# Three products with one adjacency: the second layer's two products as one merged product, then turned to node order

### What is the reference?

```python
deg = jnp.maximum((adj != 0).astype(jnp.float32).sum(-1), 1.0) ** (-0.5)
h = jnp.maximum(_layernorm(x, axis=-1), 0.0)
y = h                                   # adj: 8192 x 8192, x and y: 8192 x 64, W[k]: 128 x 64
for k in range(2):
    agg = adj @ y
    y = jnp.tanh(jnp.concatenate([agg, y], axis=1) @ W[k])
x = x + y
h = jnp.maximum(_layernorm(x, axis=-1), 0.0)
sub = h - deg[..., None] * (adj @ h)
return x + jnp.maximum(sub @ L1_W + L1_b, 0.0)
```

### Which lines change?

The two products of the second layer become one: the weights lie side by side in `w1`, and two matmuls, each over one half of the partitions and with 128 output rows, write `turned` and `prod`. ScalarE copies the neighbour part to `feat_t` and the self part to `partial`. `x1_turn` then turns the neighbour part to node order with four transposes. The own block is streamed after the second block of the next row (in row 1 still after the first), and VectorE adds its sums to `partial` in place of a copy on ScalarE. For the last row, block (7, 5) is streamed in two passes, as (7, 6) was already, and the last tanh reads a VectorE sum.

```diff
         minus_half = sb("minus_half", [P, NB * KT])
         w0 = sb("w0", [P, 2, P])
-        w1 = sb("w1", [P, P + F])
+        w1 = sb("w1", [P, P])
         w3 = sb("w3", [P, P])
-        w0a, w0x, w1a, w1x = w0[:, 0], w0[:, 1], w1[:, 0:P], w1[:, P:P + F]
+        w0a, w0x = w0[:, 0], w0[:, 1]
         bias = sb("bias", [P, F])
...

             def x1_products(row):
+
                 if row == 0:
                     pe.wait_ge(w1_in, 4 * 16)
-                pair = banks[row % 3]
                 pe.wait_ge(act_ready, row + 1)
                 pe.wait_ge(cat_kept, 2 * NB + row)
-                nc.tensor.matmul(pair[1][0:F, :], w1x[F:P], act_t[F:P, :], start=(row == 0), stop=False,
-                                 skip_group_check=True)
-                nc.tensor.matmul(pair[0][F:P, :], w1x[0:F], act_t[0:F, :], start=(row == 0), stop=False,
-                                 skip_group_check=True)
-                to_nodes(act_t, w1a)
+                pe.wait_ge(self_kept, NB + 2 * row)
+                nc.tensor.matmul(turned[:, :], w1[0:F, :], act_t[0:F, :], start=True, stop=True, skip_group_check=True)
+                nc.tensor.matmul(prod[:, :], w1[F:P, :], act_t[F:P, :], start=True, stop=True,
+                                 skip_group_check=True).then_inc(prod_done, 1)
+
+            def x1_turn(row):
+                pe.wait_ge(feat_kept, NB + 2 * row + 2)
+                pe.wait_ge(self_kept, NB + 2 * row + 1)
+                turn(feat_t)

             def own_part(row):
                 pe.wait_ge(cat_kept, 2 * NB + row + 1)
-                stream((0, row, row), second(banks[row % 3]))
+                stream((0, row, row), second(banks[row % 3], row == 0))
                 owned[row] = pairs[0]

             def x2_turn(r):
                 pe.wait_ge(act_ready, 2 * NB - r)
                 if r == LAST:
-                    pe.wait_ge(half_ready, 1)
+                    pe.wait_ge(cat_kept, 3 * NB)
                 turn(act_t)
...
                     if fresh and r > 2:
                         pe.wait_ge(agg2_kept, 2 * (r - 2))
-                    if col >= r or (r, col) == (LAST, LAST - 1):
+                    if col >= r or (r, col) in ((LAST, LAST - 2), (LAST, LAST - 1)):
                         emit = first(pair, fresh)
                     elif (r, col) == (1, 0):
                         emit = apart(pair, True)
                     else:
                         emit = both(pair, fresh)
                     if i == 0:
-                        stream((0, r, col), emit, {2: lambda: x1_products(row - 1)})
+                        between = {2: lambda: x1_products(row - 1)}
+                        if row == 1:
+                            between[3] = lambda: x1_turn(0)
+                        stream((0, r, col), emit, between)
+                        if row == 1:
+                            own_part(0)
+                    elif i == 1 and row > 1:
+                        stream((0, r, col), emit, {1: lambda: x1_turn(row - 1)})
                         own_part(row - 1)
                     else:
                         stream((0, r, col), emit)
                 swept[row] = pairs[0]

-            stream((0, LAST, LAST - 1), second(banks[LAST % 3]), {2: lambda: x1_products(LAST)})
+            stream((0, LAST, LAST - 2), second(banks[LAST % 3]), {2: lambda: x1_products(LAST)})
+            stream((0, LAST, LAST - 1), second(banks[LAST % 3]), {1: lambda: x1_turn(LAST)})
             own_part(LAST)
...
                                             ALU.add).then_inc(pre_ready, 1)

+            def keep_agg2(row):
+                dve.wait_ge(pair_read, owned[row])
+                dve.wait_ge(self_kept, NB + 2 * row + 2)
+                for half in range(2):
+                    lo, hi = (1 - half) * F, (2 - half) * F
+                    nc.vector.tensor_tensor(partial[lo:hi, row, :], banks[row % 3][half][lo:hi, :],
+                                            partial[lo:hi, row, :], ALU.add).then_inc(agg2_kept, 1)
+
             def x2_sum(r):
-                dve.wait_ge(pair_read, summed[r])
+                dve.wait_ge(pair_read, owned[LAST] if r == LAST else summed[r])
                 dve.wait_ge(norm_step, 6 * (NB + LAST - r))
-                dve.wait_ge(agg2_kept, 2 * (r + 1))
+                if r < LAST:
+                    dve.wait_ge(agg2_kept, 2 * (r + 1))
+                else:
+                    dve.wait_ge(self_kept, NB + 2 * NB)
                 for half in range(2):
...
                 y = by_half(xres[:, r * GW:(r + 1) * GW])
                 x2 = by_half(turned[:, :])
-                dve.wait_ge(turned_done, NB + 2 * q + 1)
+                dve.wait_ge(turned_done, 2 * NB + 2 * q + 1)
                 for half in range(2):
...
             x1_sum(0)
             for row in range(1, NB):
-                for r, col in row_blocks(row, NB):
+                for i, (r, col) in enumerate(row_blocks(row, NB)):
+                    if i == 2:
+                        keep_agg2(row - 1)
                     if is_counted((0, r, col)):
                         count((0, r, col))
                 x1_sum(row)

+            x2_sum(LAST)
             count((1, LAST - 1, LAST))
...
                 lo, hi = half * F, (half + 1) * F
                 act.dma_start(w0[lo:hi, :, lo:hi], w0_d.rearrange("(t f) g -> f t g", f=F)).then_inc(w0_in, 16)
-            act.wait_ge(blank_made, 2)
             for half in range(2):
                 lo, hi = half * F, (half + 1) * F
                 act.dma_start(w1[lo:hi, lo:hi], w1_d[0:F, :]).then_inc(w1_in, 16)
-                act.dma_start(w1[lo:hi, P:P + F], w1_d[F:P, :]).then_inc(w1_in, 16)
-            act.wait_ge(blank_made, 3)
+                act.dma_start(w1[lo:hi, F - lo:P - lo], w1_d[F:P, :]).then_inc(w1_in, 16)
+            act.wait_ge(blank_made, 2)
             for half in range(2):
...
                 nc.scalar.activation(act_t[:, :], pre[:, :], ACT.Tanh).then_inc(act_ready, 1)
                 act.wait_ge(prod_done, NB + row + 1)
-                keep_cat(row, F)
-                act.wait_ge(pair_read, owned[row])
-                if row < LAST:
-                    for half in range(2):
-                        lo, hi = (1 - half) * F, (2 - half) * F
-                        nc.scalar.copy(partial[lo:hi, row, :], banks[row % 3][half][lo:hi, :]).then_inc(agg2_kept, 1)
+                if row > 0:
+                    act.wait_ge(turned_done, NB + row)
+                nc.scalar.copy(feat_t[0:F, :], turned[0:F, :]).then_inc(feat_kept, 1)
+                nc.scalar.copy(partial[F:P, row, :], turned[F:P, :]).then_inc(self_kept, 1)
+                nc.scalar.copy(feat_t[F:P, :], prod[F:P, :]).then_inc(feat_kept, 1)
+                nc.scalar.copy(partial[0:F, row, :], prod[0:F, :]).then_inc(self_kept, 1)
+                act.wait_ge(turned_done, NB + row + 1)
+                nc.scalar.copy(cat_part(row, F), by_tile(turned)).then_inc(cat_kept, 1)

...
                 q = LAST - r
                 cast_tally(r)
-                if r == LAST:
-                    nc.scalar.activation(act_t[F:P, :], acc[r % 2][0][F:P, :], ACT.Tanh).then_inc(half_ready, 1)
-                    nc.scalar.activation(act_t[0:F, :], acc[r % 2][1][0:F, :], ACT.Tanh).then_inc(act_ready, 1)
-                else:
-                    act.wait_ge(pre_ready, 2 * NB + 2 * q)
-                    act.wait_ge(turned_done, NB + 2 * q)
-                    nc.scalar.activation(act_t[:, :], pre[:, :], ACT.Tanh).then_inc(act_ready, 1)
+                act.wait_ge(pre_ready, 2 * NB + 2 * q + 2)
+                act.wait_ge(turned_done, 2 * NB + 2 * q)
+                nc.scalar.activation(act_t[:, :], pre[:, :], ACT.Tanh).then_inc(act_ready, 1)
+                if r < LAST:
                     for half in range(2):
...
```

More of the change, by code:

```diff
@@ L168, in gnn_program @@
         act_ready = sem("act_ready")
-        half_ready = sem("half_ready")
         agg2_kept = sem("agg2_kept")
@@ L331, in g2_product @@
                     pe.wait_ge(w3_in, 2 * 16)
-                pe.wait_ge(feat_kept, 2 * NB - r)
+                pe.wait_ge(feat_kept, 4 * NB - r)
                 if r < LAST:
@@ L508, in norm_last @@
                 if i > 0:
-                    dve.wait_ge(turned_done, i if i <= NB else 2 * i - NB)
+                    dve.wait_ge(turned_done, i if i < NB else 2 * i)
                 nc.vector.scalar_tensor_tensor(out=by_tile(node), in0=by_tile(centred), scalar=0.0,
@@ L576, in finish @@
             def finish(r):
-                dve.wait_ge(turned_done, 3 * NB + r + 1)
+                dve.wait_ge(turned_done, 4 * NB + r + 1)
                 if r > 0:
@@ L610, in _ @@
             nc.vector.memset(w0[:, :, :], 0.0).then_inc(blank_made, 1)
-            nc.vector.memset(w1[:, :], 0.0).then_inc(blank_made, 1)
             nc.vector.memset(w3[:, :], 0.0).then_inc(blank_made, 1)
@@ L686, in keep_feats @@
             def keep_feats(i):
```

(2 more changed lines are left out.)

### What does the profiler show before the change?

How to read it: one execution, slowest core, us unless ns; L and a number is a source line. 1 busy time by engine, 2 the same in 40 slices (tenths; PEclk the granted TensorE clock), 3 DMA queues, 4 the chain that set the end, 5 groups by cost and what they waited for, 6 DMA issues and landing times.

```text
span 1424.0 us, 12094 instructions
## 1 busy us (share of the span) xinstructions
PE 1402.0 (98%) x4944; PEld 554.7 (39%) x4944; DVE 756.4 (53%) x755; ACT 70.9 (5%) x118; POOL 37.6 (3%) x25
## 2 busy tenths in 40 slices
PE   6999999999999999999999999999999999999998
PEld 3433333433433343444433443434434443333333
DVE  5222533635915657829934663936826924644234
ACT  2200000000000000000001001000000000000000
POOL 2100000000000000000000000000000000000020
PEclk9999999999999999999999999999999999999999
DMA  9999999999979987957956999999999989999998
GB/s 367 420 421 421 421 422 421 422 419 423 421 294 415 396 369 306 421 217 324 383 210 253 421 400 372 388 346 423 356 366 422 397 323 423 421 422 420 400 422 339
DMA packets 77143, 542.07 MB, mean 381 GB/s; under 512 B 9376, under 2 KB 9632, under 8 KB 11552
## 3 DMA queue, kind: packets, MB, share of 16 engines
q1 hardware_dynamic: 76176, 541.10, 93.3%
q10 hardware_dynamic: 912, 0.20, 0.1%
HBM read 539.16 MB, written 2.10 MB: 380 GB/s over the span
## 4 chain that ended last, share of the span: by engine, by line
PE 93%; DMA 6%; DVE 0%; ACT 0%; issue 0%; POOL 0%; POOLq 0%
PE acc L217 60%; PE side L217 28%; DMA ring<-in_adj 6%; PE prod L275 2%; PE turned L269 1%; PE side L299 1%; PE acc L308 0%; PE acc L381 0%; DMA xres<-in_x 0%; PE prod L284 0%; PE side L308 0%; ACT cat L693 0%; POOL rstd L765 0%; DVE centred L498 0%; DVE pre L500 0%
## 5 line engine op out<-in xcount | busy, mean ns | idle before, releaser
L217 PE MATMUL acc<-ring,cat 128*128 128x512 f32 (+1 forms) x2752 | 914.2, 594 | 5.0 <-DMA ring<-in_adj 3.0
L524 DVE SCALAR_TENSOR_TENSOR tally<-ring,tally 128x1024 uint8<-128x1024 f32 x504 | 617.4, 1225 | 107.5 <-DMA ring<-in_adj 75.8
L217 PEld LDWEIGHTS acc<-ring,cat 128*128 128x128 f32 (+1 forms) x2752 | 362.5, 165 | 533.2 <-issue 520.5
L217 PE MATMUL side<-ring,cat 128*64 128x512 f32 (+1 forms) x1696 | 425.1, 595 | 1.1 <-DMA ring<-in_adj 1.1
L217 PEld LDWEIGHTS side<-ring,cat 128*64 128x64 f32 (+1 forms) x1696 | 143.4, 144 | 256.4 <-issue 252.6
L569 DVE TENSOR_TENSOR partial<-partial,side 128x512 f32<-128x512 f32 x34 | 23.4, 687 | 152.9 <-PE side L217 152.9
L521 DVE TENSOR_SCALAR tally<-ring 128x1024 uint8<-128x1024 f32 x8 | 5.6, 694 | 120.2 <-DMA ring<-in_adj 120.1
L765 POOL TENSOR_TENSOR rstd<-var,minus_half 128x8 f32<-128x8 f32 x16 | 26.2, 1638 | 1316.3 <-DVE var L504 1316.3
L547 DVE TENSOR_TENSOR pre<-acc,partial 64x512 f32<-64x512 f32 x14 | 9.7, 690 | 83.5 <-PE acc L217 83.3
L538 DVE TENSOR_TENSOR pre<-acc,partial 64x512 f32<-64x512 f32 x12 | 8.3, 688 | 79.5 <-PE acc L217 79.3
L721 ACT ACTIVATE act_t<-pre 128x512 f32<-128x512 f32 x8 | 5.0, 629 | 533.7 <-DVE pre L538 533.7
(11 more groups left out here) (62 smaller groups left out, 179.9 us busy)
## 6 DMA issues: line engine op xcount, KB each, us to landing
ring<-in_adj SPq DMA_DIRECT2D x512, 1024.0 KB, 13.1
xres<-in_x SPq DMA_DIRECT2D x8, 256.0 KB, 16.0
out<-xres SPq DMA_DIRECT2D x7, 256.0 KB, 17.5
out<-xres SPq DMA_DIRECT2D x2, 128.0 KB, 1.7
w<-in_w ACTq DMA_DIRECT2D x6, 16.0 KB, 8.8
w<-in_w ACTq DMA_DIRECT2D x2, 32.0 KB, 7.8
bias<-in_b ACTq DMA_DIRECT2D x1, 32.0 KB, 12.6
```

What stands on the lines that cost most here:

```text
L217: return nc.tensor.matmul(out, weights, ring[:, n % RING, s, half * HALF:(half + 1) * HALF], start=start, stop=False, skip_group_check=True)
L524: nc.vector.scalar_tensor_tensor(out=tally[:, row], in0=tile_in, scalar=0.0, in1=tally[:, row], op0=ALU.not_equal, op1=ALU.add).then_inc(c ...
```

### What were the times without the change?

| | |
|---|---|
| time, median of 3 runs | 1425.26 us (1425.13 to 1425.81) |
| profiled execution: time, span | 1425.84 us, 1424.0 us |
| busy TensorE / VectorE / ScalarE | 98% / 53% / 5% |
| ring loads (L782), whole kernel | 541.10 MB, 93.3% of the 16 DMA engines' time |
| GB/s in slices of 35.6 us, from 36 us on | 420 to 423 up to 392 us, then 294 415 396 369 306 421 217 324 383 210 up to 748 us |
| TensorE waits for the last row's tanh (L741) | 0.7 us, once |
| two half tanhs of the last row (L740, L741) | 0.592 us, 0.591 us |
| tanh of a whole row (L721, L745) | 0.63 us |
| sum of a half row on VectorE (L538, L547) | 0.69 us |

### Faster or slower?

The kernel now needs 0.65% more time.

The changed kernel takes 1435.2 us (1432.81 to 1435.95, 6 runs) where the kernel before took 1425.53 us beside it (1425.13 to 1426.33): a ratio of 1.0065, interval 1.0056 to 1.0075. It is slower by 9.7 us in medians. The profiled execution, at 1432.81 us the fastest of the six, has a span of 1430.9 us, 6.9 us more than before.

A forecast was written before the change was run, and what follows sets the result against it. TensorE was taken to bound the first sweep from its second row on, the DMA row 0 and early row 1. The terms -2.1 + 0.3 + 1.0 = -0.8 us gave 1424.5 us, range 1421.5 to 1429.5.

The forecast's parts named there:

- Extra copies on ScalarE and sums on VectorE have room: On ScalarE and VectorE: the added copies and sums fit in beside existing work; no cost was entered in the sum.
- The saving in TensorE's work: At row ends, merged product 1.0 us, four transposes 0.68 us: saves 0.32 to 0.35 us a row, 2.1 us over six.
- The tail of the last row: Before the second sweep: two VectorE sums and one tanh, 2.0 us, replace two half tanhs, 1.2 us; exposed, +1.0 us with handover.
- the two passes of block (7, 5): Behind the last row: two half-width passes of 7.1 us replace 32 matmuls, 13.9 us; +0.3 us.
- The strongest way to slower: Own blocks held longer leave three chunks ahead; DMA stalls another 7 us, rows 4 and 5 starve; about 1430 us; slower 0.23.
- the premise that TensorE sets the pace from the second row on: First sweep: TensorE shows no idle time between 306 and 430 us, so a TensorE saving counts there.

### Why was the prediction wrong?

**The main cause: one wait at the wrong place in VectorE's queue.** The forecast was 1424.5 us with 1421.5 to 1429.5 as its range; 1435.2 us came out. The change gave VectorE a sum for the last row that waits for the end of the last own block (the diagonal block that closes the first sweep), and put it ahead of the count of the non-zeros in block (6, 7), which waits for nothing but its loads. VectorE took the two in the order of its program: it stood idle for 20.04 us and then did 10.23 us of counting, while the norm of the last row, and with it TensorE, waited. TensorE stopped for 6.52 us, and then worked at half clock long enough to lose 1.39 us more. With those two lines exchanged the changed kernel took 1425.58 us, level with the 1425.29 us of the kernel before; with nothing but the count made late, the kernel before took 1432.57 us.

**The step that failed** was "Extra copies on ScalarE and sums on VectorE have room", which put them at nothing; the one sum that the prediction did price, ahead of the last tanh, it priced for TensorE alone. It gives no row for the room; the only figures on record that bear on it are the busy shares (53% for VectorE, 5% for ScalarE). A busy share says how much more work an engine can take; it doesn't say what a new wait holds up behind it. The row that would have told was to be had: before, VectorE counts from 736.77 to 747.0 us and waits 7.31 us for the turned tanh after that, so the count was hidden with 7 us to spare, and the diff puts a wait that ends at 751 us in front of it. The spare time of the norm itself was 2.1 us (ready at 760.83 us, wanted at 762.96 us). The count began at 752.57 us, 15.8 us later than before; less the two spare times that is 6.4 us, and TensorE's wait measured 6.52 us.

The Trainium skill (PSUM — Partial Sum Buffer, Engine vs sequencer instructions) states that the queues of ScalarE, VectorE and GpSimd are strictly first in, first out. The trace agrees: the count began only at 752.57 us, behind the sum that ran at 751.24 us, though with the two lines exchanged it began at 731.75 us and waited for no load.

**The half clock** was no term of the forecast at all. Granted clock by stretches, kernel after (length, busy of PE, PEld, DVE, ACT, POOL, then PEclk, DMA share, GB/s):

```profile
763.00:765.00 2.00, 0.00 (x0) 0.00 (x0) 1.90 (x5) 0.00 (x0) 0.00 (x0) 1.00 0.06 25
765.00:767.00 2.00, 0.00 (x0) 0.00 (x0) 1.67 (x4) 0.00 (x0) 0.15 (x1) 0.60 0.00 0
767.00:769.00 2.00, 0.00 (x0) 0.00 (x0) 0.48 (x1) 0.00 (x0) 1.49 (x1) 0.50 0.00 0
769.00:771.00 2.00, 1.73 (x6) 1.01 (x8) 1.97 (x3) 0.58 (x1) 0.00 (x0) 0.50 0.00 0
771.00:773.00 2.00, 2.00 (x8) 0.60 (x6) 1.86 (x3) 0.01 (x1) 0.00 (x0) 0.69 0.00 0
773.00:775.00 2.00, 2.00 (x11) 0.59 (x8) 1.90 (x2) 0.00 (x0) 0.00 (x0) 1.00 0.00 0
```

While TensorE stands idle its granted clock falls from 1.00 to 0.50 (2.4 to 1.2 GHz), and after the work begins again at 769.27 us it stays there into the stretch from 771 to 773 us. So a wait of 6.52 us cost 7.9 us. With the two lines exchanged the clock is 1.00 throughout this stretch. The Trainium skill (TensorE: Matmul & The Clock Gate, What's actually happening) gives the same two levels, the lower one for an idle array. The trace agrees: 0.50 in the stretch from 767 to 769 us, in which TensorE did nothing.

**The saving in TensorE's work was nearly right.** It was put at 0.32 to 0.35 us a row, for six rows. From tanh to tanh, rows 3, 4 and 5 went from 112.81, 50.66 and 57.53 us to 112.51, 50.37 and 57.22 us: 0.30, 0.29 and 0.31 us. Row 6 saved only 0.09 us (105.79 to 105.70 us), for a reason that the trace doesn't show.

**The tail of the last row was sized wrong, to the other side.** The new sums ahead of the last tanh were to cost 1.0 us; TensorE's wait for that tanh fell from 0.66 to 0.46 us. Before, ScalarE had a 1.04 us cast of the tallies between the end of the own block and the two half tanhs (1.2 us); after, the cast begins at 739.54 us, well ahead, and two sums (1.41 us) and one tanh (0.63 us) are no longer than the 2.2 us that they replace. Of the 0.3 us that the two passes of block (7, 5) were to cost nothing is seen either: from row 6's tanh to the turn of the last tanh the time fell from 122.66 to 121.75 us.

**The strongest way to slower was named, but with the wrong place and size.** It said that own blocks held one block longer leave too few loaded chunks, so that TensorE starves in rows 4 and 5, for 1430 us. Moving the own blocks alone, in the kernel before, cost 2.6 us (1427.86 against 1425.29 us), by the trace all at the start of row 2, where the DMA is barely ahead; between 418 and 740 us the trace of that kernel has no wait of TensorE. So the premise that TensorE sets the pace from the second row on does not hold at the start of row 2: even the kernel before waits there for two loads, 0.55 us each. In the changed kernel the tanh of row 2 comes 1.62 us later than before (305.81 against 304.19 us), and from there to the turn of the last tanh it is 1.90 us faster. Cost and savings cancel: with VectorE's order mended, the rest of the change, own blocks included, comes to nothing (ratio 1.0005, 0.9996 to 1.0015). By subtraction, all of the change but the own blocks and the misplaced sum then brings 1427.86 - 1425.58 = 2.3 us; it was not run alone.

**What stays open:** the traces account for 6.52 + 1.39 us, of which 0.8 us is given back at the very end, where the kernel before waits 0.60 us for its last loads and the changed one doesn't. The exchange of the two lines is worth 8.7 to 9.6 us in medians. The 2 us or so between lie in executions that were not traced: the two traced ones of the changed kernel took 1432.81 and 1433.73 us, less than the medians of their runs (1435.2 and 1434.3 us). Their cause is open.

### What carries over to other kernels?

When work or a wait is moved to another engine, read the timeline of that engine around the place and ask what stands behind it in the queue: a wait for late data belongs behind all work whose inputs are already there, however idle the engine is on average. Work that needs no load (a block already in the ring) helps where the DMA is least ahead; here moving it one block later cost 2.6 us at one such place and nothing in the rows behind it. A wait of TensorE like these, of 5 to 6.5 us, is to be priced with the half-clock work that follows it, 1.4 to 2 us here.

### What did the runs show that was not expected?

- An idle time of 5.12 us (the kernel before with the count made late) cost 1.95 us of half-clock work, one of 6.52 us (the changed kernel) 1.39 us, and the same gap in a second trace of the changed kernel (6.51 us) 1.55 us: in these three traces the surcharge did not grow with the gap.
- Where TensorE takes chunks as they land, the profile shows only part of its wait: with the own blocks moved, at the start of row 2, one chunk in 2.49 us against 1.72 us of work is a wait of 0.77 us a chunk, of which 0.55 us stand as idle. The profile models the ends of matmuls; the distance between starts is the safer reading.
